# Reordering ScalarE's decode work in a dense layer's first chunk, with two more pieces scaled beside attention

### What does this kernel compute?

```python
def dequant_nvfp4(W_packed, scales, block=BLOCK_SIZE):
    low = W_packed & 15
    high = W_packed >> 4 & 15
    idx = jnp.stack([low, high], axis=-1).reshape(N, -1)
    vals = NVFP4_LUT[idx]
    vals = vals.reshape(N, K // block, block) * scales[:, :, None]
    return vals.reshape(N, K)
...
gate = jnp.einsum('th,nh->tn', xt, Wg)
up = jnp.einsum('th,nh->tn', xt, Wu)
gelu = jnp.tanh(0.7978845608028654 * (gate + 0.044715 * gate ** 3)) * gate * 0.5 + gate * 0.5
out = jnp.einsum('tn,hn->th', gelu * up, Wd)
```

### Which lines change?

Beside attention ScalarE converts and GpSimd multiplies four pieces, not two: piece 2 behind unit 9 and piece 3 behind unit 11. Their high and low parts stay in the dense layer, where that of piece 2 comes before the first step. In a step of the first chunk ScalarE no longer begins with the convert and the high part: it activates, makes the high part of a piece that is multiplied already, then the high part of the inner product, and converts the next piece last. VectorE ends the step with the low part of the piece that ScalarE has just split. The loads of the scales move with the multiplies.

```diff
-def attention(..., codes=None, decoder=None, n_decoded=0):
+def attention(..., codes=None, decoder=None, n_decoded=0, n_scaled=0):
...
-        def piece_at(u, lead):
+        def piece_at(u, lead, until):
             n, rest = divmod(u.n - 5 - lead, 2)
-            return n if 0 <= n < n_decoded and rest == 0 else None
+            return n if 0 <= n < until and rest == 0 else None
...                                              # SyncE, attention
-                    for n in range(n_decoded + 2):
-                        if u.n == (2 + n if n < 2 else 8 + 2 * n):
+                    for n in range(n_scaled):
+                        if u.n == (2 + n if n < 2 else 4 + 2 * n):
                             decoder.load(sp, n)
...                                              # GpSimd, attention
-                if piece_at(u, 0) is not None:
-                    decoder.multiply(pool, piece_at(u, 0))
+                if piece_at(u, 0, n_scaled) is not None:
+                    decoder.multiply(pool, piece_at(u, 0, n_scaled))
...                                              # ScalarE, attention
-                if piece_at(u, 0) is not None:
-                    decoder.convert(act, piece_at(u, 0))
-                if piece_at(u, 1) is not None:
+                if piece_at(u, 0, n_scaled) is not None:
+                    decoder.convert(act, piece_at(u, 0, n_scaled))
+                if piece_at(u, 1, n_decoded) is not None:
                     act.wait_ge(stacks.qk_stored, 16 * 4 * NCH)
-                    decoder.high(act, piece_at(u, 1))
+                    decoder.high(act, piece_at(u, 1, n_decoded))
...                                              # the dense layer
-        def decoding(c, m):
-            if c:
-                return []
-            return [n for n in ([n_decoded, n_decoded + 1] if m == 0 else [n_decoded + 1 + m]) if n < decoder.n]
+        def splitting(c, m):
+            n = n_decoded + 1 + m
+            return n if c == 0 and n < decoder.n else None
+        def converting(c, m):
+            n = n_scaled + m
+            return n if c == 0 and n < decoder.n else None
...                                              # GpSimd, dense layer (SyncE's loads likewise)
-            for n in range(n_decoded, decoder.n):
+            for n in range(n_scaled, decoder.n):
                 decoder.multiply(pool, n)
...                                              # VectorE, dense layer, end of step(c, m)
-                for piece in decoding(c, m):
-                    if piece > n_decoded:
-                        decoder.low(dve, piece - 1)
+                if splitting(c, m) is not None:
+                    decoder.low(dve, splitting(c, m))
...
+            decoder.low(dve, n_decoded)          # before the first step
...                                              # ScalarE, dense layer, step(c, m)
-                for piece in decoding(c, m):
-                    decoder.convert(act, piece)
-                    if piece > n_decoded:
-                        decoder.high(act, piece - 1)
                 act.wait_ge(gate_done, n + 1)
                 wait(act, gated, n - 1)
                 act.activation(gs[:, n % 2, :], ps_gu[:, gate_bank(n), :], ACT.Gelu_apprx_tanh).then_inc(acted, 1)
+                if splitting(c, m) is not None:
+                    decoder.high(act, splitting(c, m))
                 act.wait_ge(gated, n + 1)
                 act.activation(inner_high[:, q, :], inner[:, q, :], ACT.Copy).then_inc(inner_high_done, 1)
+                if converting(c, m) is not None:
+                    decoder.convert(act, converting(c, m))
...
+            decoder.high(act, n_decoded)         # before the first step
...
+SCALED_BESIDE_ATTENTION = BESIDE_ATTENTION + VALUES   # 4
```

More of the change, by code:

```diff
@@ L547, in attention @@
 def attention(nc, tag, x_sb, ident, ident_bf, mask_q, stacks, pitch, causal, scale, normed,
-              codes=None, decoder=None, n_decoded=0):
+              codes=None, decoder=None, n_decoded=0, n_scaled=0):
     hu, hd, rows = stacks.hu, stacks.hd, stacks.rows
@@ L988, in body @@
                     codes.put(dve, u.n, both, mag)
-                if piece_at(u, 2) is not None:
-                    decoder.low(dve, piece_at(u, 2))
+                if piece_at(u, 2, n_decoded) is not None:
+                    decoder.low(dve, piece_at(u, 2, n_decoded))
                 spread(u.n - LAG)
@@ L1007, with mlp @@
 NORM_AT = NM - 6
-def mlp(nc, tag, x_sb, ident, xn, decoder, n_decoded):
+def mlp(nc, tag, x_sb, ident, xn, decoder, n_decoded, n_scaled):
     turn_at = {NORM_AT + 1: 0, NORM_AT + 2: 1}
@@ L1057, in _ @@
         def _(sp):
-            for n in range(n_decoded + 2, decoder.n):
+            for n in range(n_scaled, decoder.n):
                 decoder.load(sp, n)
@@ L1104, in _ @@
                     step(c, m)
-                    if c == 0 and m == decoder.n - n_decoded - 1:
-                        decoder.low(dve, decoder.n - 1)
                     if c and m == 0:
@@ L1139, in _ @@
                     step(c, m)
-                    if c == 0 and m == decoder.n - n_decoded - 1:
-                        decoder.high(act, decoder.n - 1)
                     if c + 1 < NCH:
@@ L2092, in program @@
                 attention(nc, "att0", x_sb, ident, ident_bf, mask_q, stacks, 32, True, (D // 16) ** -0.5,
-                          lambda b: None if b else xn, codes, decoder, BESIDE_ATTENTION)
+                          lambda b: None if b else xn, codes, decoder, BESIDE_ATTENTION, SCALED_BESIDE_ATTENTION)
             decoder.allocate(s0, decoder.n)
-            mlp(nc, "mlp", x_sb, ident, xn, decoder, BESIDE_ATTENTION)
+            mlp(nc, "mlp", x_sb, ident, xn, decoder, BESIDE_ATTENTION, SCALED_BESIDE_ATTENTION)
         nc.all_engine_barrier(sems_to_clear=range(first_sem, nc.free_semaphores[0]))
```

### What does the profiler show before the change?

The page is one execution under the profiler, slowest core; times in us unless marked ns, Lnnn a source line. Parts: engine busy times, 40 slices in busy tenths (PEclk is TensorE's granted clock), DMA queues, the critical chain, the costliest instruction groups (busy, mean ns, idle before and its releaser), DMA issues. The chain is left out here.

```text
span 1401.0 us, 21357 instructions
## 1 busy us (share of the span) xinstructions
PE 1256.7 (90%) x6241; PEld 881.2 (63%) x6241; DVE 765.6 (55%) x2026; ACT 451.1 (32%) x889; POOL 493.8 (35%) x594
## 2 busy tenths in 40 slices
PE   5879998988899999969799979669999999999975
PEld 3555555656688888856455546447777777777743
DVE  6668877833534343356445535835555555555556
ACT  1215544545533333223234422712222222222210
POOL 7003332324200000020300000957777777777720
PEclk9969999999999999989899989879999999999988
DMA  7798665501000000016643202076677666643257
GB/s 273 224 209 130 98 94 77 85 10 43 18 1 0 1 0 1 1 38 240 194 120 100 73 1 90 19 221 216 200 211 215 202 191 205 211 130 84 49 157 263
DMA packets 107295, 164.51 MB, mean 117 GB/s; under 512 B 24295, under 2 KB 56923, under 8 KB 107200
## 3 DMA queue, kind: packets, MB, share of 16 engines
q1 hardware_dynamic: 89824, 122.49, 33.2%
q0 software_dynamic: 15264, 38.69, 9.6%
q10 hardware_dynamic: 2112, 2.10, 0.4%
HBM read 122.43 MB, written 48.69 MB: 122 GB/s over the span
## 5 line engine op out<-in xcount | busy, mean ns | idle before, releaser
L1788 PE MATMUL experts_ps_gu<-experts_wgu,experts_xt 128*128 x636 | 226.0, 478 | 2.2 <-ACT experts_xt L1834 2.2
L921 DVE TENSOR_REDUCE att_mx<-att_ps 128x1 f32<-128x512 f32 (+3 forms) x240 | 151.8, 652 | 89.1 <-PE att_ps L721 53.3
L721 PE MATMUL att_ps<-stacks_ks,stacks_qs 96*128 96x512 f32 (+4 forms) x384 | 156.7, 476 | 29.7 <-PEq L165 16.2
L1917 POOL DMA_INDIRECT y_parts<-experts_y,moe_target x159 | 163.1, 1026 | 56.7 <-issue 37.5
L1911 POOL DMA_INDIRECT experts_x<-x_rows,moe_source x159 | 155.1, 976 | 58.3 <-issue 47.4
L1834 ACT ACTIVATE experts_xt<-experts_ps_x 128x256 f32<-128x256 f32 x159 | 60.9, 383 | 332.4 <-PE experts_ps_x L1777 326.5
L857 ACT ACTIVATE att_pt<-att_ps 128x1024 f32<-128x1024 f32 (+3 forms) x160 | 121.7, 764 | 133.8 <-PE att_ps L743 133.3
L1808 PE MATMUL experts_ps_y<-experts_wd,experts_ht 96*128 x636 | 163.7, 379 | 0.9 <-DVE experts_ht L1865 0.9
L1788 PEld LDWEIGHTS experts_ps_gu<-experts_wgu,experts_xt 128*128 128x128 f32 x636 | 108.2, 190 | 68.4 <-issue 34.9
L1865 DVE COPY experts_ht<-experts_ps_h 96x256 f32<-96x256 f32 x159 | 66.9, 421 | 119.4 <-PE experts_ps_h L1798 119.2
L721 PEld LDWEIGHTS att_ps<-stacks_ks,stacks_qs 96*128 96x128 f32 (+1 forms) x384 | 80.1, 213 | 81.8 <-issue 43.3
(11 more groups left out here) (224 smaller groups left out, 2225.3 us busy)
## 6 DMA issues: line engine op xcount, KB each, us to landing
experts_wgu<-L_ffn_w_gate_up SPq DMA_DIRECT2D x64, 352.0 KB, 3.4
stacks_qs<-q_parts SPq DMA_DIRECT2D x112, 128.0 KB, 3.2
stacks_ks<-k_parts SPq DMA_DIRECT2D x112, 128.0 KB, 3.4
experts_wd<-L_ffn_w_down SPq DMA_DIRECT2D x64, 192.0 KB, 4.0
combine_got<-y_parts SPq DMA_DIRECT2D x24, 512.0 KB, 8.8
v<-stacks_values SPq DMA_DIRECT2D x4, 1024.0 KB, 6.6
stacks_vs<-v SPq DMA_DIRECT2D x16, 256.0 KB, 6.0
dense_words<-codes SPq DMA_DIRECT2D x3, 1024.0 KB, 10.7
```

The lines of the kernel that those rows point to most:

```text
L721: ins = pe.matmul(out, qs[a][z][0:rows_a, h, i * P:(i + 1) * P], ks[a][z][0:rows_a, h, 0:width(i)], start=a == 0, stop=a == last_part and ...
L921: dve.tensor_reduce(mx[:, hs[0]:hs[-1] + 1, i], ps_1[:, (u.n * ng + g) % 2, 0:len(hs) * width(i)] .rearrange("p (h w) -> p h w", h=len(hs) ...
L1788: ins = pe.matmul(ps_gu[:, u.bank, 0:2 * FE], xt[:, u.bank, k, :], at_place(wgu, u, k), start=k == 0, stop=k == KD - 1)
L1917: pool.indirect_dma_start(out=parts_dram[:, :], out_offset=bass.IndirectOffsetOnAxis(ap=target[:, n:n + 1], axis=0), in_=y[n % L][:, :], i ...
```

### How fast was the old version?

| what | us |
|---|---|
| median of 3 runs | 1405.24 (1405.06 to 1406.17) |
| span of the profiled execution | 1401.0 |
| TensorE busy in it | 1256.7 (90%) |
| VectorE, GpSimd, ScalarE busy in it | 765.6, 493.8, 451.1 |
| one step of the first chunk, by the starts of two converts (326.69 and 332.53) | 5.84 |
| 50 us of later steps (400 to 450): TensorE busy | 50.00 |
| VectorE's join (L395) in the unit that starts near 201 us | 0.56 |
| GpSimd's select (L684) in the same unit | 0.41 |
| first activation of the dense layer starts at | 322.75 |
| its first gate product starts at | 317.75 |

### What was predicted before the run?

The prediction took TensorE to be the limit in attention, without slack, and a serial ScalarE-VectorE loop in the dense layer's first chunk. Its terms, 3.6 + 0.8 - 0.3 = plus 4.1 us, gave 1409.3 us, range 1402.5 to 1411.5 us.

### Did it help?

The edit hardly moved the run time (+0.31%).

| kernel | median us | range us |
|---|---|---|
| before, 20 runs | 1405.33 | 1402.22 to 1409.63 |
| changed, 20 runs | 1409.74 | 1407.34 to 1411.70 |

The ratio of changed to before is 1.0031 with a 95% interval of 1.0024 to 1.0038: the change makes the kernel about 4.4 us slower. The profiled execution of the changed kernel took 1410.33 us, its span is 1408.6 us.

What follows compares the result with a forecast made beforehand.

Steps and rivals of the forecast that it cites:

- first term: Attention, multiply of piece 3 behind unit 11: it meets VectorE's join of two SBUF operands, plus 3.6 us.
- second term: Attention, multiply of piece 2 behind unit 9: its unit already waits for VectorE's statistics, plus 0 to 2 us, taken as 0.8.
- third term: Dense layer's first chunk: low part holds multiply about 0.7 us, step stays 5.9 us; earlier start, minus 0.3 us.
- strongest way to the other side: Dense layer: low part does not hold the multiply; 6 us gained, 1403.6 us; chance of faster by over 0.2%: 0.14.

### Why was the prediction right?

The main cause of the slowdown: GpSimd's multiply of a decoded piece and VectorE's operations on SBUF operands exclude each other, and the change puts two multiplies of 2.3 to 2.5 us into attention, whose TensorE has no slack. With these two multiplies cut to 32 of 1024 columns and everything else of the change kept, the unit of attention in which piece 3 is multiplied went from 16.0 back to 12.6 us, and the kernel took 1403.89 us, level with the kernel before (ratio 1.0003, 0.9987 to 1.0019), where the changed kernel takes 1409.74 us (ratio 1.0031, 1.0024 to 1.0038).

- The prediction said +4.1 us, 1409.3 us against 1405.24 us; measured are 1409.74 us against 1405.33 us, +4.4 us. The direction and the causes were right. That the sum met the time so closely is partly luck, as the terms show.
- The first term was +3.6 us for the multiply of piece 3, taken from a unit of the kernel before that had such a multiply. The unit grew by 3.42 us: VectorE's join took 2.57 us and not 0.56 us, TensorE idled for 1.93 us, and the rest went to the lower clock, 0.77 of full speed in the 6 us behind the wait. With the join left out of this unit, and the multiply in place, the unit took 12.70 us and the next one 13.12 us in place of 12.6 us. The time of that run fell by less than the 3 us that this calls for (1408.48 us, ratio 1.0025, 1.0009 to 1.0041); the reason is open.
- This term rested on one trace, and that was luck. The unit with the multiply of piece 0 is the same in all seven traces (both kernels and five variants), and its join was held every time, to 2.56 to 2.58 us. In four of them it took 15.63 to 15.97 us at a granted clock of 0.89, in three 14.01 to 14.40 us at 1.00; the changed kernel's own trace is one of the three, with 14.32 us. A profile of that kind would have given a term of 1.4 to 1.8 us. For the multiply of piece 3 the three traces that kept the full multiply and the join, or had fills in its place, all show 15.97 to 16.01 us.
- The Trainium skill, page "SBUF — State Buffer", section "Who interferes with whom", says that VectorE and GpSimd share a port pair as an exclusive lock: VectorE needs the read side for its second SBUF input and the whole pair in its two-port modes, and an instruction of GpSimd that only writes does not stop the two-input kind. By that rule the traces agree: the join (two inputs) was held by the multiply, at 2.57 us. With four fills of zero in place of the multiply, which read nothing, it took 0.56 us, while a shift of one tensor by a constant was held by a fill, at 1.20 us and not 0.35 us. The unit then took 15.97 us, as much as with the multiply.
- The second term was +0.8 us for the multiply of piece 2, of 0 to 2 us. It held the 128 x 4 operation on the variance, which took 1.25 us and not 0.17 us. Its unit took 23.60 us: 2.17 us more than in the profile before, 0.7 us more than in two other executions, one without this multiply and one with it cut short. Without a full multiply the unit varies by 1.5 us, and the term can't be measured more narrowly.
- The third term was the dense layer, where the prediction let VectorE's low part hold the multiply by about 0.7 us, so that the step stayed what it was, and counted 0.3 us for the earlier start. The hold was right: it is 0.77 us, and with the two low parts swapped a step fell from 5.73 to 5.21 us. The sizes were too small: the layer gained 1.74 us up to the end of its first chunk. 0.78 us of it came from the steps, which take 5.73 us and not the forecast 5.9 us, because ScalarE starts its next operation some 0.1 us before a row ends and the multiply itself needs 2.26 us and not 2.39 us. 0.96 us came ahead of the first inner high part. The prediction had the first up product run at the low clock to its end; in the changed kernel TensorE's rows drop from 0.63 to 0.39 us 3.5 us after the first gate product, where before they did so after 6.0 us.
- With the order of the dense layer changed alone, and nothing moved to attention, the layer gained 0.46 us in the same stretch (0.77 us in the steps, less 0.32 us lost at the start), and the kernel took 1404.22 us (ratio 1.0000, 0.9988 to 1.0011).
- Added up, the traces give 3.42 + 2.17 - 1.74 = +3.85 us, or +2.4 us with 0.7 us for the multiply of piece 2; the measured ratio is worth +3.4 to +5.3 us. Taken at +3.85 us, an attention term that was too small and a gain that was too small cancel.
- The strongest way to the other side, 1403.6 us with nothing held back in the dense layer, did not come about, since the low part did hold the multiply. (Its own terms, eight steps of 0.65 us and 1.1 us, add up to 6.3 us and not 6.) It was close to what freeing it gives: with the two low parts swapped, and both multiplies still in attention, the kernel took 1403.82 us (ratio 0.9990, 0.9975 to 1.0005).

### What carries over to other kernels?

Before work is moved to an idle GpSimd beside a busy VectorE, look in the trace for a row of VectorE that is much longer than its twins, and lay GpSimd's rows beside it: here one join of 2.56 us, otherwise 0.56 us, gave the collision away. Read its price from more than one execution, since the same held join cost its unit from 1.4 to 3.4 us by the clock that followed. GpSimd's idle time was not free here; the unit pays in the engine that waits for VectorE, and twice when the clock falls. Where a multiply must run beside VectorE, start it beside operations that it does not hold: VectorE's row maxima, which read PSUM, kept their 1.29 us for two beside it, and so did the aggregate of the statistics its 0.38 us. Place VectorE's two-operand work so that it ends before the multiply's inputs are ready; swapping two instructions was worth 4.3 us in this chunk.

### What was not expected of the hardware?

- Four fills of 128 x 1024, 4.1 us together, cost their unit of attention as much as one multiply of 2.5 us (15.97 us against 16.00 us), though they left the two-operand join at 0.56 us. They held operations with one SBUF tensor and a constant; even one of 128 x 16 elements took 1.01 us and not 0.17 us.
- The row of a held operation holds its wait as well. GpSimd's multiply reads 3.03 us in the first chunk, of which 0.77 us lie under VectorE's low part and 2.26 us behind it, so the busy time of GpSimd on the page (499.1 us, 493.8 us before) grew by waits and not by work.
- A wait of 1.93 us cost 3.42 us. The unit in which piece 3 is multiplied took 12.58 us in the kernel before and 12.60 us with the multiply cut short, at a granted clock of 1.00, where TensorE never waited. After a wait the outcome was one of two: in the unit with the multiply of piece 0 waits of 1.33 to 1.74 us left the clock at 1.00 in three traces, and waits of 1.59 to 1.94 us went with 0.89 in four. The length of the wait alone does not tell which.
- The unit in which piece 2 is multiplied waits for VectorE's statistics in every kernel, and without a full multiply it took 21.43, 22.95 and 22.96 us with the same work on VectorE, at granted clocks of 0.84, 0.70 and 0.78. The shortest had the highest clock; the two others show that the clock is not all of it.
